# Two packed attentions in one pipeline: moving the casts of the high parts behind the maxima, and the ones-matmuls of the denominators in front of the weighing

## The chip, the core and the metric

The kernel runs on one core of a Trainium2 chip. The metric is the device time of one execution in microseconds (us), median of several runs. The engines are TensorE (PE; its weight loads are shown apart as PEld), VectorE (DVE), ScalarE (ACT), GpSimd (POOL) and SyncE (SP), which here only issues transfers.

## What is computed

The reference is a small two-layer network: a linear attention and two mixtures of experts, then a main attention with 16 heads, and on its context two attentions of 4 heads of width 64 in a row, "causal" and "meta", each over 4 sequences. For the last stage, of which this document speaks, it comes to this:

```python
def _mha(xq, xkv, Win, bi, Wout, bout, nh):            # nh = 4, hd = 64, 1024 tokens
    q, k, v = ...                                       # xq @ Win + bi, by head
    scores = jnp.einsum('bhqd,bhkd->bhqk', q, k) / jnp.sqrt(hd)
    probs = jax.nn.softmax(scores, axis=-1)
    ctx = jnp.einsum('bhqk,bhkd->bhqd', probs, v)
    return ctx.transpose(0, 2, 1, 3).reshape(b, sq, h) @ Wout + bout
...
causal_ctx = _mha(hidden_states, hidden_states, ca_Win, ..., CAUSAL_HEADS)
ctx = ctx * (1.0 - CAUSAL_W) + causal_ctx * CAUSAL_W
meta_ctx = _mha(ctx, ctx, mc_Win, ..., META_HEADS)
ctx = ctx * (1.0 - META_W) + meta_ctx * META_W
return ctx @ Wo + bo
```

## The kernel before

Earlier stages take the first 2570 us; the last stage, `packed_attentions` (L2190), takes the rest. It runs 8 turns (n = 0 to 7: attention 0 with sequences 0 to 3, then attention 1), each of 4 heads (h), each head of 4 steps (t), and a tail. Every engine has its own queue, written out by hand, and walks the same list of steps (`Packed.steps`, L2108); semaphores tie the queues together.

In one step TensorE (its `turn`, L2474) does: four score matmuls in float32r for a block of 128 keys of the head h (`scores`, L2420: high parts, then the rest with the maximum in a spare row), the first half of the step's "tests", four score matmuls for a block of the second half of the head before, the second half of the tests, a projection "unit" of the next sequence where there is one (L2389), and the weighing of the values by the exponentials of the step before (`weigh`, L2427: eight float32 matmuls, 64 columns each, in two halves of the array). Units stand in the second and third step of the heads 1, 2 and 3, in turns 0 to 6.

Tests are what VectorE empties from two small PSUM buffers, `test` (L2383, L2648), which are used in turn: TensorE can begin a test only when the test two before it has been emptied. Four of them in each step are the block products whose row maxima the next head (in the step t = 3 the one after) needs (`maximum`, L2402 and L2659). One in each head is the transposed maxima ("rows", t = 3), one the denominators ("den", L2412): eight matmuls with a matrix of ones, 32 columns each in four quarters of the array, over the sums of the exponentials of the head h - 2; VectorE copies them out (`take_denominators`, L2672), and SyncE carries them through memory and back (L2320). From the output projections of the sequence before there are tests behind the maxima in (2, 2), (2, 3) and (3, 0), and, in attention 1, of the last product in (3, 1) to (3, 3) (`later_tests`, L2104).

VectorE (its `turn`, L2729) does in a step: at t = 3 the joining of the maxima; at t = 0 the casts of the high parts of q and k of the head h + 2 to float32r (`high_parts`, L2653); the tests; at t = 3 the inverse of the denominators; from t = 1 the additions of the exponentials of the two blocks to the sums (`add_early`, `add_late`, L2678 to L2692); at t = 1 the normalising of the head h - 3 (L2700). The last addition for the head h - 2 is in the step t = 3 of the head h - 1.

ScalarE takes the exponentials of both blocks, at t = 0 copies two halves of q and k behind them (`copy_head`, L2577), at t = 1 copies the finished context out of PSUM first. GpSimd (L2618) waits for both the casts (`high_done`) and the copies (`copied`), subtracts twice to get the low parts (`split_head`, L2599), then copies the values of the head into place; in the second head of turns 5 to 7 it also adds a bias to the rows of the output (L2613).

Of the kernel before, what the change touches and what calls it, by code (L numbers as in the profile page):

```python
# [1587 lines left out]
class Main(Turns):  # L1588
# [4 lines left out]
    CONTEXT_AT, INVERT_AT, NORMAL_AT, ROWS_AT = 1, 3, 5, 6  # L1593
# [16 lines left out]
    def tests_at(self, g, t, first, last):  # L1610
        if t < self.ROWS_AT:
            tests = [("max", g + 1, self.early + self.MAXIMA * t + n) for n in range(self.MAXIMA)]
        else:
            tests = [("max", g + 2, self.MAXIMA * (t - self.ROWS_AT) + n) for n in range(self.MAXIMA)]
            if t == self.ROWS_AT:
                tests.insert(self.MAXIMA // 2, ("rows", g + 1, 0))
        if last:
            tests = [x for x in tests if x[1] < GROUPS]
        if t == self.NORMAL_AT and not (first and g == 0):
            tests += [("den", g - 1, chunk) for chunk in range(QC)]  # L1620
        return tests
# [458 lines left out]
class Packed:  # L2080
# [6 lines left out]
    BLOCK = ST // 2  # L2087
    STEPS = MH * BLOCK
    RING = 3
    FIRST_MAX_AT, ROWS_AT, CONTEXT_AT, INVERT_AT, NORMAL_AT = 3, 3, 1, 3, 1  # L2090
    PER_STEP = 4


# [20 lines left out]

    def tests_at(self, h, t, now):
        tests = []
        if t == self.CONTEXT_AT and not (now.first and h < 2):
            tests.append(("den", h - 2, 0))
        if t < self.ROWS_AT:
            ahead = [("max", h + 1, self.PER_STEP * (t + 1) + n) for n in range(self.PER_STEP)]  # L2120
        else:
            ahead = [("rows", h + 1, 0)] + [("max", h + 2, n) for n in range(self.PER_STEP)]
        if not now.tail:
            tests += [x for x in ahead if not (now.last and x[1] >= MH)]
        if not (now.first or now.tail):
            tests += self.later_tests(h, t)
        return tests

    def units_before(self, n):
# [60 lines left out]
def packed_attentions(nc, d, keep):  # L2190
# [20 lines left out]
    with ExitStack() as stack:  # L2211
# [26 lines left out]
        den = m.sb("den", [P, 2, SEQ // P])  # L2238
# [44 lines left out]
        with nc.Block() as block:  # L2283
# [89 lines left out]
            def _(pe):  # L2373
                counts = {}

                def take_unit():

                    c = counts["unit"]
                    wait(pe, unit_used, c.base + c.n - 1)
                    c.next()  # L2380
                    return score[(c.n - 1) % 2]
# [7 lines left out]
                def project(a, n, half):  # L2389

                    tile = take_unit()
                    if n == "v":
                        for t in range(4):
                            for c in range(DC):
                                last = pe.matmul(tile[:, t * DIM:(t + 1) * DIM], xT[:, c, (4 * half + t) * P:(4 * half + t + 1) * P], w["v"][:, a, c, :], start=c == 0, stop=c == DC - 1)  # L2395
                    else:
                        for chunk in range(QC):
                            for c in range(DC):
                                last = pe.matmul(tile[:, chunk_at(chunk)], w[n][:, a, c, half * P:(half + 1) * P], xT[:, c, chunk_at(chunk)], start=c == 0, stop=c == DC - 1)  # L2399
                    last.then_inc(unit_done, 1)  # L2400
# [73 lines left out]
                def turn(now):  # L2474
                    n, plan, before = now.n, plans[now.before[0]], now.before[0]
                    counts["unit"] = Count(plan.units_before(n))
                    counts["test"] = Count(plan.tests_before(n), parity=plan.parity(n))
                    for s, (h, t, fresh, old, units, tests) in enumerate(plan.steps(now)):
                        if t == 0 and fresh:
                            pe.wait_ge(max_in, (n * MH + h + 1) * 16)  # L2480
                        tests = list(tests)
                        split = (len(tests) + 1) // 2
                        if fresh:
                            scores(h, t)
                        for x in tests[:split]:
                            do_test(n, before, *x)
                        if old:
                            scores((h - 1) % MH, t + BLOCK)
                        for x in tests[split:]:
                            do_test(n, before, *x)  # L2490
                        for unit in units:
                            if unit == ("q", 0):
                                pe.wait_ge(xT_in, n * 16 + 32)
                            project(now.next[0], *unit)
                        if s > 0:
                            g, u = divmod(s - 1, BLOCK)
                            parts = [(g, u)] * (not now.tail) + [((g - 1) % MH, u + BLOCK)] * (not (now.first and g == 0))
                            weigh((s, n * MH + g), parts, plan.exps(now, s - 1)[1])
                        elif not now.first:
                            weigh((s, n * MH - 1), [(MH - 1, BLOCK - 1), (MH - 2, ST - 1)], plan.units_before(n))  # L2500
# [144 lines left out]
            def _(dve):  # L2645
# [13 lines left out]
                def maximum(u):  # L2659
                    dve.tensor_reduce(neg_max_half[:, u // QC, u % QC:u % QC + 1], take_test()[:, :], AX.X, ALU.max, negate=True).then_inc(test_used, 1)  # L2660

                def maxima_joined():
                    dve.drain()
                    dve.tensor_tensor(neg_max[:, :], neg_max_half[:, :, 0], neg_max_half[:, :, 1], ALU.min).then_inc(neg_max_ready, 1)
                    dve.drain()
# [40 lines left out]
                def do_test(n, before, kind, x, y):  # L2706

                    if kind == "max":
                        maximum(y)
                    elif kind == "rows":  # L2710
                        maxima_rows(n * MH + x)
                    elif kind == "den":
                        take_denominators(n * MH + x)
                    elif kind == "out":
                        if (x, y) == (0, 0):
                            dve.wait_ge(residual_in, n * 16)
                        at = mixed[:, x, chunk_at(y)]
                        dve.scalar_tensor_tensor(at, take_test()[:, :], bias_out[:, before[0], x:x + 1], at, ALU.add, ALU.add).then_inc(test_used, 1)
                        if ("out", x, y) == plans[0].outs[-1]:
                            dve.drain().then_inc(mixed_ready, 1)  # L2720
                    else:
                        if x == 0:
                            dve.wait_ge(x1_biased, before[1] + 1)
                        at = x1[:, 2 * x:2 * x + 2, :].rearrange("p t n -> p (t n)")
                        dve.scalar_tensor_tensor(at, take_test()[:, :], META_SCALE, at, ALU.mult, ALU.add).then_inc(test_used, 1)
                        if x == plans[1].finals - 1:
                            dve.drain().then_inc(rows_ready, 1)

                def turn(now):  # L2729
                    n, first, last, plan = now.n, now.first, now.last, plans[now.before[0]]  # L2730
                    counts["test"] = Count(plan.tests_before(n), parity=plan.parity(n))
                    for s, (h, t, fresh, old, units, tests) in enumerate(plan.steps(now)):
                        number = n * MH + h
                        has_den = not (first and h < 2)
                        if t == Packed.ROWS_AT and fresh and not (last and h + 1 == MH):
                            maxima_joined()
                        if t == 0 and fresh and not (last and h >= 2):
                            high_parts((h + 2) % MH, plan.units_before(n) if h == 0 else plan.exps(now, s - 1)[1])
                        for x in tests:
                            do_test(n, now.before, *x)  # L2740
                        if t == Packed.INVERT_AT and has_den:
                            invert(number - 2)
                        if fresh and t > 0:
                            add_early(h, t, plan.exps(now, s)[0], number)
                        if old and t > 0:
                            add_late((h - 1) % MH, t + BLOCK, plan.exps(now, s)[1], number - 1)
                        if t == Packed.NORMAL_AT and not (first and h < 3):
                            normalise((h - 3) % MH, number - 3, now.attention if h == 3 else now.before[0])
# [155 lines left out]
```

## Time and profile before

| | us |
|---|---|
| median of 3 runs (lowest, highest) | 3695.44 (3692.11, 3699.65) |
| the profiled execution | 3692.97 |
| its span | 3691.2 |
| busy in the span: PE, DVE, ACT, POOL | 3013.8, 2372.3, 1326.5, 856.8 |
| last stage: from about 2570 to the end | 1121 |

A matmul's end in the records is modelled, and neighbours overlap, so for TensorE the starts are read. "issue" is idle time in which the engine waited for nothing that the profile shows. The weighing closes each step on TensorE, so the distance between two starts of L2436 is the length of a step.

### The profile page before, as it was taken

What the parts mean: (1) busy time and instruction counts of PE and PEld (TensorE: products, weight loads), DVE (VectorE), ACT (ScalarE), POOL (GpSimd) and SP (SyncE); (2) the same over time, 40 slices, a digit from 0 to 9 for tenths busy, and PEclk for the clock granted to TensorE, in tenths of its full rate; (3) what the DMA queues carried; (4) which work ended last, traced back from release to release, by engine and by line L of the source; (5) the groups of instructions that cost most, each with busy time, mean ns of one, the idle gap of its engine ahead of it and who ended that gap; (6) DMA issues with size and microseconds to landing.
All of it is one profiled execution on the core that took longest, in us unless ns stands there. A gap on an engine that the chain in (4) does not pass through costs nothing. (4 is left out here: it accounts for less than half of the span.)

```text
span 3691.2 us, 45117 instructions
## 1 busy us (share of the span) xinstructions
PE 3013.8 (82%) x14970; PEld 1709.3 (46%) x14971; DVE 2372.3 (64%) x3826; ACT 1326.5 (36%) x1575; POOL 856.8 (23%) x530
## 2 busy tenths in 40 slices
PE   7814888845998996798799899896999999998986
PEld 4402677645998995122223222221444444444443
DVE  4567676545666664677677676783676666676673
ACT  2100211121443432155455455454343344343331
POOL 1200566512554443010110111000211111121110
PEclk9855899957999998599999899997999999999998
DMA  3100343351222223403303312301010011011011
GB/s 118 69 30 6 79 90 81 52 191 59 51 57 76 56 33 68 72 12 60 67 9 55 69 37 28 59 5 49 12 33 16 35 44 44 10 56 55 6 44 58
DMA packets 121862, 189.35 MB, mean 51 GB/s; under 512 B 35453, under 2 KB 85650, under 8 KB 115280
## 3 DMA queue, kind: packets, MB, share of 16 engines
q1 hardware_dynamic: 94960, 152.80, 16.1%
q0 software_dynamic: 26752, 34.64, 5.9%
q8 instruction: 84, 1.38, 0.2%
q14 instruction: 66, 0.54, 0.1%
HBM read 124.65 MB, written 61.08 MB: 50 GB/s over the span
## 5 line engine op out<-in xcount | busy, mean ns | idle before, releaser
L2015 DVE TENSOR_REDUCE main_neg_max_half<-main_test 128x1 f32<-128x512 f32 x1024 | 652.1, 685 | 235.8 <-PE main_test L1838 222.0
L1945 ACT ACTIVATE main_probs<-main_score 128x1024 f32<-128x1024 f32 x512 | 501.0, 1022 | 433.9 <-PE main_score L1853 433.4
L1838 PE MATMUL main_test<-main_k_stack,main_q_stack 96*128 96x512 bf16 x1024 | 385.9, 409 | 112.5 <-DVE main_neg_max_half L2015 70.0
L2541 ACT ACTIVATE packed_probs<-packed_score 128x1024 f32<-128x1024 f32 x256 | 262.3, 1024 | 443.7 <-PE packed_score L2424 440.6
L2660 DVE TENSOR_REDUCE packed_neg_max_half<-packed_test 128x1 f32<-128x512 f32 x512 | 332.3, 686 | 96.1 <-PE packed_test L2405 88.1
L1853 PE MATMUL main_score<-main_q_stack,main_k_stack 98*128 98x512 bf16 x1024 | 311.8, 388 | 19.8 <-ACT main_mod L1929 6.0
L1838 PEld LDWEIGHTS main_test<-main_k_stack,main_q_stack 96*128 96x128 bf16 x1024 | 85.8, 98 | 520.0 <-DVE main_neg_max_half L2015 460.7
L1865 PE MATMUL main_acc<-main_probs,main_v 128*32 128x512 f32 x2048 | 279.6, 615 | 5.9 <-DVE main_context L2007 4.3
L2405 PE MATMUL packed_test<-packed_k_a,packed_q_a 128*128 128x512 f32 x512 | 213.2, 457 | 84.3 <-DVE packed_neg_max_half L2660 63.0
L2436 PE MATMUL packed_acc<-packed_probs,packed_v 128*64 128x512 f32 x1024 | 260.5, 616 | 0.0
L2605 POOL TENSOR_TENSOR packed_q_a<-packed_raw_q,packed_q_a 64x1024 fp32r<-64x1024 f32 x32 | 75.9, 2372 | 680.3 <-ACT packed_k_a L2581 679.5
L2423 PE MATMUL packed_score<-packed_q_a,packed_k_a 128*128 128x512 f32 x512 | 217.7, 425 | 0.3 <-DMA packed_q_b<-scratch_head_max 0.3
L2424 PE MATMUL packed_score<-packed_q_b,packed_k_b 128*128 128x512 f32 x512 | 202.8, 396 | 0.0
L1383 ACT ACTIVATE ffn_hT<-ffn_up,ffn_bias,ffn_scale 128x256 f32<-128x256 f32 x288 | 145.3, 561 | 155.1 <-PE ffn_up L1423 155.0
L2405 PEld LDWEIGHTS packed_test<-packed_k_a,packed_q_a 128*128 128x128 f32 x512 | 97.5, 191 | 197.6 <-DVE packed_neg_max_half L2660 121.4
L1853 PEld LDWEIGHTS main_score<-main_q_stack,main_k_stack 98*128 98x128 bf16 x1024 | 95.9, 99 | 140.8 <-issue 32.8
L2423 PEld LDWEIGHTS packed_score<-packed_q_a,packed_k_a 128*128 128x128 f32 x512 | 96.7, 189 | 123.1 <-issue 71.6
L1337 POOL DMA_INDIRECT scratch_x<-ffn_result,ffn_add_token x72 | 121.9, 1693 | 73.8 <-DVE ffn_result L1496 61.4
L1704 POOL CAST main_parts<-main_proj 128x1024 bf16<-128x1024 f32 x14 | 14.6, 1040 | 515.0 <-DVE main_proj L1998 508.0
L1328 POOL DMA_INDIRECT ffn_rows<-scratch_xn,ffn_gather_token x76 | 80.4, 1058 | 210.5 <-DVE ffn_gather_token L1470 197.4
L2436 PEld LDWEIGHTS packed_acc<-packed_probs,packed_v 128*64 128x64 f32 x1024 | 64.8, 137 | 135.6 <-issue 130.0
L774 ACT ACTIVATE ffn_act_h<-ffn_up_w 128x512 f32<-128x512 f32 x64 | 37.1, 590 | 233.0 <-PE ffn_up_w L804 233.0
(398 smaller groups left out, 6418.4 us busy)
## 6 DMA issues: line engine op xcount, KB each, us to landing
keep_ffn_w_raw<-in_l_w SPq DMA_DIRECT2D x16, 1024.0 KB, 6.0
keep_ffn_w_raw<-in_l_w SPq DMA_DIRECT2D x24, 512.0 KB, 4.5
main_q_stack<-scratch_q_parts SPq DMA_DIRECT2D x48, 256.0 KB, 9.9
main_k_stack<-scratch_k_parts SPq DMA_DIRECT2D x48, 256.0 KB, 19.3
packed_rden<-scratch_rden SPq DMA_DIRECT2D x32, 256.0 KB, 3.5
scratch_q_parts<-main_parts SPq DMA_DIRECT2D x8, 768.0 KB, 4.0
scratch_k_parts<-main_parts SPq DMA_DIRECT2D x8, 768.0 KB, 6.0
scratch_xn<-linattn_xn SPq DMA_DIRECT2D x4, 1024.0 KB, 6.6
```

What stands on the lines that cost most here:

```text
L1383: act.activation(hT[:, t, :], up[t // 2][:, t % 2 * WIDE:(t % 2 + 1) * WIDE], ACT.Silu, bias=bias1[n][:, t:t + 1], scale=scale1[n][:, t:t ...
L1838: pe.matmul(take_test()[:, :], q_stack[0:STACK, h, t * P:(t + 1) * P], k_stack[0:STACK, h, chunk_at(chunk)], start=True, stop=True).then_i ...
L1853: last = pe.matmul(tile[:, chunk_at(chunk)], k_stack[0:STACK + MAX_PARTS, h, t * P:(t + 1) * P], q_stack[0:STACK + MAX_PARTS, h, chunk_at( ...
L1865: last = pe.matmul(acc[32 * j:32 * j + 32, chunk_at(chunk)], v[:, t, g * GROUP + j, :], probs[t % 2][j][:, chunk_at(chunk)], start=t == 0, ...
L1945: act.activation(probs[t % 2][j][:, :], take_unit()[:, :], ACT.Exp).then_inc(unit_used, 1)
L2015: dve.tensor_reduce(neg_max_half[:, x // QC, x % QC:x % QC + 1], take_test()[:, :], AX.X, ALU.max, negate=True).then_inc(test_used, 1)
L2405: pe.matmul(take_test()[:, :], q_a[:, h, t * P:(t + 1) * P], k_a[:, h, chunk_at(chunk)], start=True, stop=True).then_inc(test_done, 1)
L2423: pe.matmul(tile[:, chunk_at(chunk)], k_a[:, h, t * P:(t + 1) * P], q_a[:, h, chunk_at(chunk)], start=True, stop=False)
L2424: last = pe.matmul(tile[:, chunk_at(chunk)], k_b[:, h, t * P:(t + 1) * P], q_b[:, h, chunk_at(chunk)], start=False, stop=True)
L2436: last = pe.matmul(acc[own(h), chunk_at(chunk)], v[:, t, h, :], probs[h % 2][t % RING][:, chunk_at(chunk)], start=t == 0, stop=t == ST - 1 ...
L2541: act.activation(probs[h % 2][t % RING][:, :], take_unit()[:, :], ACT.Exp).then_inc(unit_used, 1)
L2660: dve.tensor_reduce(neg_max_half[:, u // QC, u % QC:u % QC + 1], take_test()[:, :], AX.X, ALU.max, negate=True).then_inc(test_used, 1)
```

## The change

In the plan of the tests the denominators move from the step t = 1, where they were the first test, to the step t = 0, where they are the last. TensorE takes them off the end of the list and issues them behind the units, directly in front of the weighing. VectorE takes the tests of a step before the casts of the high parts, so that at t = 0 it reduces the maxima, copies the denominators and then casts. No operation is added or taken away. `FIRST_MAX_AT` was not used.

```diff
-    FIRST_MAX_AT, ROWS_AT, CONTEXT_AT, INVERT_AT, NORMAL_AT = 3, 3, 1, 3, 1
+    ROWS_AT, DEN_AT, CONTEXT_AT, INVERT_AT, NORMAL_AT = 3, 0, 1, 3, 1
...
     def tests_at(self, h, t, now):
         tests = []
-        if t == self.CONTEXT_AT and not (now.first and h < 2):
-            tests.append(("den", h - 2, 0))
...
         if not (now.first or now.tail):
             tests += self.later_tests(h, t)
+        if t == self.DEN_AT and not (now.first and h < 2):
+            tests.append(("den", h - 2, 0))
         return tests
...
                         tests = list(tests)
+                        beside_weighing = [tests.pop()] if tests and tests[-1][0] == "den" else []
                         split = (len(tests) + 1) // 2
...
                             project(now.next[0], *unit)
+                        for x in beside_weighing:
+                            do_test(n, before, *x)
                         if s > 0:
...
                             maxima_joined()
+                        for x in tests:
+                            do_test(n, now.before, *x)
                         if t == 0 and fresh and not (last and h >= 2):
                             high_parts((h + 2) % MH, plan.units_before(n) if h == 0 else plan.exps(now, s - 1)[1])
-                        for x in tests:
-                            do_test(n, now.before, *x)
                         if t == Packed.INVERT_AT and has_den:
```

## Rows read from the trace of the kernel before

**Rows 1.** Table of stretches: us, busy (instructions) PE, PEld, DVE, ACT, POOL, clock, DMA.

```profile
2930.00:3060.00 130.00, 118.83 (x442) 58.02 (x442) 87.77 (x126) 52.26 (x51) 21.43 (x12) 0.99 0.10 33
```

**Rows 2.** List of waits from 2600 to 3630 us: total, times, longest.

```profile
PEld packed_test L2405 <- DVE packed_neg_max_half L2660: 121.4, 154, 4.5
...
DVE packed_den_rows L2675 <- PE packed_test L2417: 105.0, 30, 5.1
...
PEld packed_test L2405 <- DVE packed_den_rows L2675: 21.4, 29, 0.8
```

**Rows 3.** Timeline, turn 5, first head, t = 0: start, us, operation, [idle before, releaser].

```profile
3243.92 0.68 DVE L2656 CAST packed_q_a<-packed_raw_q 64x1024 fp32r<-64x1024 f32 x1
...
3245.12 2.56 DVE L2660 TENSOR_REDUCE packed_neg_max_half<-packed_test 128x1 f32<-128x512 f32 x4
...
3245.85 0.19 PEld L2405 LDWEIGHTS packed_test<-packed_k_a,packed_q_a 128*128 128x128 f32 x1 [1.60 <-DVE packed_neg_max_half L2660]
...
3246.45 0.19 PEld L2405 LDWEIGHTS packed_test<-packed_k_a,packed_q_a 128*128 128x128 f32 x1 [0.41 <-DVE packed_neg_max_half L2660]
...
3246.88 1.94 PE L2436 MATMUL packed_acc<-packed_probs,packed_v 128*64 128x512 f32 x8
```

**Rows 4.** Timeline of the same head, t = 1 and t = 2.

```profile
3248.16 2.37 POOL L2605 TENSOR_TENSOR packed_q_a<-packed_raw_q,packed_q_a 64x1024 fp32r<-64x1024 f32 x1 [25.00 <-ACT packed_k_a L2581]
...
3249.87 0.62 PE L2417 MATMUL packed_test<-packed_sum_early,packed_ones 128*32 128x512 f32 x2
...
3250.68 2.36 POOL L2607 TENSOR_TENSOR packed_k_b<-packed_raw_k,packed_k_a 64x1024 fp32r<-64x1024 f32 x1
3250.87 0.19 PEld L2405 LDWEIGHTS packed_test<-packed_k_a,packed_q_a 128*128 128x128 f32 x1 [0.84 <-issue]
...
3251.12 0.69 DVE L2675 COPY packed_den_rows<-packed_test 128x512 f32<-128x512 f32 x1 [3.44 <-PE packed_test L2417]
...
3253.80 1.94 PE L2436 MATMUL packed_acc<-packed_probs,packed_v 128*64 128x512 f32 x8
...
3254.76 1.22 DVE L2684 TENSOR_TENSOR packed_sum_early<-packed_probs,packed_probs 128x1024 f32<-128x1024 f32 x1
...
3258.40 2.57 DVE L2660 TENSOR_REDUCE packed_neg_max_half<-packed_test 128x1 f32<-128x512 f32 x4
...
3260.18 1.94 PE L2436 MATMUL packed_acc<-packed_probs,packed_v 128*64 128x512 f32 x8
```

**Rows 5.** Timeline of turn 4, second head (with projections): the weighings of t = 0, 1, 2.

```profile
3145.57 1.94 PE L2436 MATMUL packed_acc<-packed_probs,packed_v 128*64 128x512 f32 x8
...
3155.74 1.94 PE L2436 MATMUL packed_acc<-packed_probs,packed_v 128*64 128x512 f32 x8
...
3159.09 2.68 DVE L2660 TENSOR_REDUCE packed_neg_max_half<-packed_test 128x1 f32<-128x512 f32 x4 [2.13 <-PE packed_test L2405]
...
3160.78 3.60 PE L2399 MATMUL packed_score<-packed_xT,packed_wk 128*128 128x512 f32 x8
...
3164.30 1.94 PE L2436 MATMUL packed_acc<-packed_probs,packed_v 128*64 128x512 f32 x8
```

**Rows 6.** Chain of waits, turn 5, fourth head, t = 0 and 1: start, us, operation.

```profile
3339.61 0.67 DVE packed_q_a L2656
...
3340.91 0.70 DVE packed_neg_max_half L2660
...
3348.03 1.04 PE packed_test L2417 x8
```

**Rows 7.** Timeline, turn 0, second head: a subtraction and an addition.

```profile
2647.11 2.34 POOL L2607 TENSOR_TENSOR packed_k_b<-packed_raw_k,packed_k_a 64x1024 fp32r<-64x1024 f32 x1
...
2647.80 2.73 DVE L2684 TENSOR_TENSOR packed_sum_early<-packed_probs,packed_probs 128x1024 f32<-128x1024 f32 x1
```

**Rows 8.** Timeline, turn 5, second head: the bias and an addition.

```profile
3279.91 4.51 POOL L2616 TENSOR_TENSOR packed_x<-packed_x,packed_b_o 128x2048 f32<-128x2048 f32 x1
...
3281.23 4.28 DVE L2684 TENSOR_TENSOR packed_sum_early<-packed_probs,packed_probs 128x1024 f32<-128x1024 f32 x1
```

## The prediction, made before the changed kernel was run

> **What bounds the kernel now.** I read the table of stretches first: between 2930 and 3060 us TensorE is busy for 118.83 of 130 us at a granted clock of 0.99, its level of 2.4 GHz, and VectorE for 87.77 [rows 1]. So the last stage is near TensorE's work, and what can be won is TensorE's remaining idle time and its switches. The list of waits names that idle time: weight loads of the maxima's matmuls (L2405) wait 121.4 us for VectorE to empty one of the two `test` buffers and 21.4 us for the copy of the denominators (L2675); that copy itself waits 105.0 us for TensorE, so there VectorE is the one in front [rows 2]. The timeline of one step of each kind then gives the place.
>
> I call T the moment at which VectorE starts the casts of a step t = 0, w0, w1, w2 the starts of the weighing (L2436) that ends the steps t = 0, 1, 2. In the step t = 0 of a head without projections T is 3243.92, the maxima begin at 3245.12, TensorE's third one can load only at 3245.85, after 1.60 us without a load, the fourth at 3246.45, and w0 = 3246.88 [rows 3]. So w0 = T + 2.96: 1.20 for the casts, 1.33 from the first reduction to the fourth matmul, 0.43 for this one. In the step t = 1 the ones-matmuls begin at 3249.87, their copy at 3251.12, and w1 = 3253.80 [rows 4]: 6.92 after w0. In a head with projections w1 is 10.17 after w0 and w2 8.56 after w1; the two steps do the same, but for the ones-matmuls and the normalising [rows 5].
>
> **The change, part by part.** *The casts behind the maxima.* The first reduction of t = 0 starts at T and not at T + 1.20. Reductions follow each other in 0.64 us (four in 2.56), and TensorE's load into the freed buffer comes 0.73 after the start of the reduction that frees it [rows 3]. The fourth maximum is then at T + 1.37.
>
> *The ones-matmuls in front of the weighing.* They take the buffer of the third maximum, so they wait for its reduction: 2 x 0.64 + 0.73 gives T + 2.01. From their start to the next weight load of the full array 1.00 passes (3249.87 to 3250.87) [rows 4]. I take this 1.00 for what the weighing waits, so w0 = T + 3.01, 0.05 later than now: the casts go out of this step and the denominators fill the hole. That price is the first unknown. Below, two rounds of 0.43 (the spacing of the fourth maximum and the weighing) give 0.86; above, 1.00 and one such switch give 1.43. I take 1.00, since the row is that of these very instructions. For 30 moved groups (two heads in the first turn, four in each of seven) the ends are 4 us of gain and 13 us of loss beside my sum.
>
> Rows first: behind the ones-matmuls TensorE's loader is idle for 0.84 us by "issue" before a full-array load [rows 4]. The Trainium skill, "TensorEngine Tiling (Array Packing)", Key Properties, says that a change of the tiling mode drains TensorE; 32 and 64 columns are two modes, so by it the neighbours would not share a mode, and a drain would stay between them. By that rule the upper end above would hold, and the gain would be 13 us smaller.
>
> *The step t = 1 without them.* It becomes the step t = 2 of the same head: four maxima, two score groups, the unit, the weighing, 8.56 in place of 10.17 [rows 5], a gain of 1.61. VectorE must be free for the first maximum 3.35 us after the weighing starts (3159.09 after 3155.74) [rows 5]; at t = 1 it has finished the casts by then, as they end about w0 + 2.4 (next part). Less the 0.05 of t = 0: 1.56 per head with projections. In a step without a unit the unit's 3.52 (3160.78 to 3164.30 [rows 5]) comes off: 5.0 in place of 6.92.
>
> *Who is delayed by the later casts.* They come behind four reductions and the copy of the denominators, which starts 1.25 after the ones-matmuls [rows 4]: T + 3.26. Copy and drain take about 0.85, the casts 1.28, so they end at T + 5.4, w0 + 2.4, and GpSimd starts its subtractions at T + 5.6. Today it starts at 3248.16, T + 4.24, on ScalarE's copy, and its two instructions end at 3253.04 [rows 4], 4.88 later; they will end at T + 10.5. Their first reader, the maxima of t = 3, comes after w2 = T + 16.3 [rows 4], so that costs nothing. SyncE's two transfers of the denominators are issued a step earlier; they were due only at t = 3.
>
> But VectorE's additions are not free while GpSimd subtracts: an addition begun at 2647.80 under a subtraction that ended at 2649.45 took 2.73 us instead of 1.22, that is to its end and 1.1 more; one begun at 3281.23 under GpSimd's 4.51 us instruction took 4.28 [rows 7, 8]. Today the additions of t = 1 start at 3254.76, behind both subtractions [rows 4]. After the change they are due 0.96 after w1 as now (3254.76 after 3253.80 [rows 4]), in a step of 5.0: w0 + 6.0 = T + 9.0. That lies under the second subtraction, which ends at T + 10.5: 1.5 us of hold. Then GpSimd's copy of the values gets in between the two additions, 0.6 more. From the start of the additions to the next maximum VectorE needs 3.64 (3254.76 to 3258.40 [rows 4]). It is free at T + 9.0 + 1.5 + 0.6 + 3.64 = T + 14.7; today it is at 3258.40 = T + 14.48.
>
> *What this leaves per head.* With projections, the maxima of t = 2 are due at w0 + 8.56 + 3.35 = w0 + 11.9 and VectorE is free at w0 + 11.7: hidden, with 0.2 us to spare. So the 1.56 stays, in 18 heads without other changes (the second head of turns 1 to 4, the third and fourth of turns 0 to 6): 28.1 us. The fourth heads of turns 1 to 6 have an output projection at t = 0 behind the maxima; there the casts cost 1.30 (3339.61 to 3340.91) and the ones-matmuls 1.04 [rows 6], 0.3 more gain each: 1.8 us. In the first head of a turn, without projections, w2 today waits for VectorE: its maxima start at 3258.40 and w2 = 3260.18 [rows 4]. As VectorE is free no earlier than before, the 1.9 us that TensorE wins at t = 1 are lost at t = 2: 7 heads x 0. In the second head of turns 5 to 7 GpSimd adds the bias behind the subtractions (4.51 us [rows 8]); it ends 1.3 us later than today, and VectorE's remaining operations take turns with it: 3 x 1.3 = 3.9 us of loss. The last two heads of the last turn have no casts; what t = 1 saves there, t = 0 pays, 0.5 us of gain in all.
>
> The sum: 28.1 + 1.8 - 3.9 + 0.5 = 26.5 us. The profiled execution took 3692.97 us, 1.77 outside its span of 3691.2; the sum gives 3666.5. The median of the runs, 3695.44, lies 2.5 above it, so I say 3667.
>
> **The rivals.** *No hold.* GpSimd might end before the additions ask, or give way between two instructions. For it: in the steady turns of this trace no addition meets a subtraction, so the hold is taken from the first turn and from the bias. Then the first heads keep 11.5 - 9.6 = 1.9 us less 0.05 (7 x 1.85 = 13) and the bias heads lose no more than now and win about 1.5 (5.4 + 3.9 - 0.9 = 8): 3667 - 21 = 3646.
>
> *The front place is dear.* The weighing stands behind the ones-matmuls in TensorE's order, and these behind a reduction; with 1.43 in place of 1.00 every moved group costs 0.43 more: 3680.
>
> *Nothing is left.* VectorE's chain through the steps, and not TensorE's, sets the heads with projections too, as it does in the first heads. Then each head wins what the first ones win, about nothing, and the time stays at 3693 to 3697. Against it: VectorE is idle for 2.13 us before the maxima of t = 2 [rows 5].
>
> *Slower: the additions lose their turn twice.* Place: t = 1 of every head with casts. If the port goes back to GpSimd for another whole subtraction (2.37 us, rows 4) before the first addition, VectorE is free 2.4 later than I reckon, at T + 17.1. A head with projections then has 1.56 - 2.2, a first one loses 2.4, a bias head 3.7: 18 x 0.64 + 7 x 2.4 + 3 x 3.7 - 2.3 = 37 us of loss, 3732. It decides from about 1.1 us beyond my T + 14.7. Against it: at 2647.80 one addition waited for one instruction only [rows 7].
>
> **How the numbers follow.** My forecast has a chance of 0.52, no hold 0.16, the dear front 0.17, nothing left 0.08, slower 0.07. A measurement of this kernel can tell about 0.2% from no change, 7.4 us: faster 0.85, same 0.08, slower 0.07. The range takes in no hold and the dear front, with the bounds of the ones-matmuls: 3644 to 3686, and leaves out the last two cases and the edges.
>
> **What the profile would show.** Right: casts behind the copy of the denominators; w1 - w0 of about 8.6 with a projection and 5.0 without, w0 - T near 3.0; the wait of L2405 for L2675 gone; the first early additions (L2684, two `probs` in) at some 2.7 us instead of 1.22 in the steady turns; in first heads w2 - w1 grown from 6.4 to about 8.2. No hold: those additions stay at 1.22. Dear front: w0 - T of 3.4. Slower: additions of 4 us and more, and idle time before the third maximum of t = 2. The prediction is wrong above all if the hold is another, or if w0 moves.

## The result, and the profile after

The changed kernel takes 3673.81 us (median of 6 runs, 3669.38 to 3681.64); the kernel before, run beside it on the same chip, 3701.63 (6 runs, 3692.11 to 3713.34). The ratio is 0.9927, with a 95% interval of 0.9904 to 0.9949: 27.8 us less. The prediction said 3667, which is 28.4 below the median of before known then, 3695.44; its own sum is 26.5, counted from the profiled execution. The time came out 6.8 us above the forecast, mostly because the median of the kernel before, with three more runs, is 6.2 us higher.

The profiled execution took 3678.91 us with a span of 3677.2. From the first weighing to the last, its last stage takes 991.30 us and that of before 1015.98: 24.7 less. What lies outside the last stage is the same code, but took 3 to 14 us less in the one profiled run of before than in all the others here (2675.2 of its span; 2685.9 after), so I compare last stages, not spans.

The starts of the weighing (L2436) give each head's four steps, t = 0 to 3. By kinds of heads, in us:

| heads | before | after | difference | forecast |
|---|---|---|---|---|
| 12 with projections (second head of turns 1 to 4, third of turns 0 to 6, fourth of turn 0) | 414.55 | 391.28 | -23.3 | -18.7 |
| fourth heads of turns 1 to 6 | 216.20 | 202.79 | -13.4 | -11.2 |
| 7 first heads (turns 1 to 7) | 182.15 | 190.00 | +7.9 | 0 |
| 3 bias heads (second of turns 5 to 7) | 95.36 | 101.84 | +6.5 | +3.9 |
| last two heads of turn 7 | 56.12 | 53.72 | -2.4 | -0.5 |
| first steps and tail | | | +0.1 | 0 |
| sum | | | -24.7 | -26.5 |

The sum lies 1.8 us from the forecast, but its parts do not: 39.1 us were won where 30.4 were forecast, and 14.3 lost where 3.9 were forecast.

The list of waits of the kernel after from 2610 to 3615 us, in the last stage (total us, times, longest):

```profile
PEld packed_test L2405 <- DVE packed_neg_max_half L2663: 108.3, 148, 7.0
...
DVE packed_den_rows L2678 <- PE packed_test L2417: 19.9, 30, 1.2
```

Against [rows 2], the copy of the denominators (now L2678) waits 19.9 us in place of 105.0, and TensorE no longer waits for that copy. Its wait for the maxima fell only from 121.4 to 108.3, and its longest one, both times in the bias head of turn 7, grew from 4.5 to 7.0: new holes have opened elsewhere.

The timeline of the kernel after, turn 5, first head, t = 0 to 2 (start, us, operation, idle before and releaser), the head of [rows 3, 4]:

```profile
3229.97 2.56 DVE L2663 TENSOR_REDUCE packed_neg_max_half<-packed_test 128x1 f32<-128x512 f32 x4
3232.20 0.62 PE L2417 MATMUL packed_test<-packed_sum_early,packed_ones 128*32 128x512 f32 x2 [0.39 <-DVE packed_neg_max_half L2663]
3233.19 1.94 PE L2436 MATMUL packed_acc<-packed_probs,packed_v 128*64 128x512 f32 x8
3233.43 0.69 DVE L2678 COPY packed_den_rows<-packed_test 128x512 f32<-128x512 f32 x1 [0.90 <-PE packed_test L2417]
3234.34 0.69 DVE L2659 CAST packed_q_a<-packed_raw_q 64x1024 fp32r<-64x1024 f32 x1 [0.22 <-issue]
3235.87 2.40 POOL L2608 TENSOR_TENSOR packed_q_a<-packed_raw_q,packed_q_a 64x1024 fp32r<-64x1024 f32 x1 [23.11 <-DVE packed_k_a L2660]
3238.31 1.94 PE L2436 MATMUL packed_acc<-packed_probs,packed_v 128*64 128x512 f32 x8
3238.41 2.36 POOL L2610 TENSOR_TENSOR packed_k_b<-packed_raw_k,packed_k_a 64x1024 fp32r<-64x1024 f32 x1
3239.13 2.72 DVE L2687 TENSOR_TENSOR packed_sum_early<-packed_probs,packed_probs 128x1024 f32<-128x1024 f32 x1
3241.07 1.26 POOL L2614 COPY packed_v<-packed_v_raw 128x512 f32<-128x512 f32 x1 [0.30 <-issue]
3244.69 1.98 DVE L2663 TENSOR_REDUCE packed_neg_max_half<-packed_test 128x1 f32<-128x512 f32 x3
3245.43 1.39 PE L2405 MATMUL packed_test<-packed_k_a,packed_q_a 128*128 128x512 f32 x2 [2.69 <-DVE packed_neg_max_half L2663]
3246.75 3.26 PE L2436 MATMUL packed_acc<-packed_probs,packed_v 128*64 128x512 f32 x8
```

With T = 3229.97, VectorE is free for the maxima of t = 2 at T + 14.72. The early addition lies under GpSimd's second subtraction and takes 2.72 us [1.22 in rows 4]. TensorE, done with its scores, sits idle for 2.69 us before the third maximum of t = 2.

The table of stretches of the kernel after (us; busy and count of PE, PEld, DVE, ACT, POOL; granted clock of TensorE; DMA share, GB/s): the steps t = 1 and 2 of turn 4, second head; t = 2 and 3 of turn 5, first head; t = 2 of the bias heads of turns 5 and 6.

```profile
3137.19:3145.73 8.54, 8.54 (x32) 4.09 (x28) 7.07 (x9) 4.33 (x5) 5.67 (x3) 1.00 0.02 2
3145.73:3154.29 8.56, 8.56 (x30) 4.10 (x29) 7.62 (x9) 3.17 (x3) 0.41 (x1) 1.00 0.00 0
...
3238.31:3246.75 8.44, 5.65 (x21) 2.76 (x20) 8.29 (x8) 2.46 (x3) 3.62 (x2) 0.96 0.80 302
3246.75:3253.52 6.77, 6.54 (x22) 2.95 (x21) 4.91 (x8) 1.38 (x2) 0.00 (x0) 0.80 0.00 1
...
3269.05:3282.59 13.54, 10.25 (x29) 4.85 (x28) 11.99 (x10) 3.16 (x3) 5.98 (x2) 0.87 0.00 1
...
3406.02:3421.04 15.02, 11.77 (x30) 5.33 (x29) 11.98 (x10) 3.17 (x3) 5.97 (x2) 0.77 0.00 0
```

The first pair is the gain: with a projection t = 1 is now as long as t = 2 [10.17 and 8.56 in rows 5]. The rest is the loss. In the kernel before, the idle time ahead of the third maximum of t = 2 and the stretches t = 2 and 3 of the same first head were:

```profile
3259.14 1.10 PE L2405 MATMUL packed_test<-packed_k_a,packed_q_a 128*128 128x512 f32 x2 [0.89 <-DVE packed_neg_max_half L2660]
```

```profile
3253.80:3260.18 6.38, 5.38 (x22) 2.66 (x21) 6.32 (x8) 2.60 (x3) 0.15 (x1) 1.00 0.85 322
3260.18:3266.27 6.09, 5.65 (x22) 2.66 (x21) 5.04 (x9) 1.41 (x2) 0.00 (x0) 1.00 0.03 2
```

The step t = 3 is the same work after the change and takes 6.77: behind the idle time TensorE's granted clock is 0.80, so part of the step ran at 1.2 GHz and not at 2.4.

### The profile page after: what moved, and what is told of

Its sections match the earlier page's. It is cut to its first block and busy times, and to the rows that moved or that the text cites. A ratio compares the mean times of both kernels' runs of the same rounds, so it can differ in the third digit from the quotient of the medians.

```text
span 3677.2 us, 45117 instructions
## 1 busy us (share of the span) xinstructions
PE 3026.3 (82%) x14970; PEld 1727.0 (47%) x14971; DVE 2416.0 (66%) x3826; ACT 1327.0 (36%) x1575; POOL 871.3 (24%) x530
## 5 line engine op out<-in xcount | busy, mean ns | idle before, releaser
L2436 PE MATMUL packed_acc<-packed_probs,packed_v 128*64 128x512 f32 x1024 | 266.1, 628 | 0.0
L2405 PEld LDWEIGHTS packed_test<-packed_k_a,packed_q_a 128*128 128x128 f32 x512 | 98.6, 193 | 143.6 <-DVE packed_neg_max_half L2663 108.3
L2436 PEld LDWEIGHTS packed_acc<-packed_probs,packed_v 128*64 128x64 f32 x1024 | 66.0, 140 | 155.3 <-issue 153.4
```

Source lines behind the costliest of these rows:

```text
L2405: pe.matmul(take_test()[:, :], q_a[:, h, t * P:(t + 1) * P], k_a[:, h, chunk_at(chunk)], start=True, stop=True).then_inc(test_done, 1)
L2436: last = pe.matmul(acc[own(h), chunk_at(chunk)], v[:, t, h, :], probs[h % 2][t % RING][:, chunk_at(chunk)], start=t == 0, stop=t == ST - 1 ...
```

## The experiments

My theory after this result: the change gains what the steps said; the late casts move GpSimd's subtractions under the additions, and this hold has a second price, a fall of TensorE's clock in the step behind the idle time it makes. The rivals: the ones-matmuls in front of the weighing are what costs in the first heads; or the longer t = 3 is the hold itself.

Ratios are against the kernel before on the same chip, with 95% intervals; the last stage is that of one profiled execution.

| kernel | median us | ratio | last stage |
|---|---|---|---|
| after, again | 3677.00 | 0.9918 (0.9903 to 0.9933) | 988.67 |
| casts alone | 3671.75 | 0.9900 (0.9884 to 0.9917) | 979.99 |
| ones-matmuls alone | 3701.56 | 0.9980 (0.9969 to 0.9990) | 1017.91 |
| casts before the copy | 3657.84 | 0.9858 (0.9841 to 0.9874) | 968.26 |
| idle time filled | 3669.05 | 0.9894 (0.9878 to 0.9911) | 984.36 |
| late bias | 3656.86 | 0.9859 (0.9838 to 0.9881) | 971.21 |
| both | 3642.77 | 0.9829 (0.9813 to 0.9846) | 956.05 |
| late GpSimd (one run) | 3691.47 | | 1000.74 |

By the medians each kernel gains 2 to 10 us more on the kernel before than by the last stage. The profiled execution of before, 3692.97 us, is shorter than its medians here, 3701.63 to 3709.46, so its last stage of 1015.98 may be short as well.

**The casts alone.** VectorE takes the tests first, and the ones-matmuls stay at t = 1 (against the kernel before):

```diff
-                        if t == 0 and fresh and not (last and h >= 2):
-                            high_parts(...)
                         for x in tests:
                             do_test(n, now.before, *x)
+                        if t == 0 and fresh and not (last and h >= 2):
+                            high_parts(...)
```

> The kernel before with the casts behind the tests of the step t = 0, and the denominators left where they were, first in t = 1. T is where VectorE could begin the casts. My theory (each part acts through the third and fourth maximum of t = 0, and GpSimd's subtractions hold VectorE's additions only when they are started late): the fourth maximum at T + 1.37, w0 = T + 1.8 in place of T + 2.96, t = 1 as long as before; the casts end at T + 3.9, ScalarE's copies still release GpSimd, so it starts about T + 4.3 as before and holds nothing for longer than 0.3 us. Gain 1.16 per head with a projection (18), about 0.9 in the first heads (7), nothing in the three bias heads: 28 us, ratio 0.9925, as much as the whole change. Rival (the gain of the change comes from taking the ones-matmuls out of t = 1, the casts only make room): half of the change or less, under 13 us, ratio 0.9965 or more.

The ratio is 0.9900: 38 us less, where 28 were expected. Its last stage is 8.7 us shorter than the shorter of the two profiled ones of the whole change (979.99 and 988.67), though the intervals of the ratios overlap. In turn 5, first head, T = 3225.81 and w0 = 3227.58, so w0 = T + 1.77. The early first additions are almost free, and the first heads end at 175.3 us (before 182.15, after 190.0). Groups by line and form (total, mean ns of one, idle), the early first additions of this kernel:

```profile
L2684 DVE TENSOR_TENSOR packed_sum_early<-packed_probs,packed_probs 128x1024 f32<-128x1024 f32 x32 | 44.3, 1384 | 0.4
```

and of the kernel after:

```profile
L2687 DVE TENSOR_TENSOR packed_sum_early<-packed_probs,packed_probs 128x1024 f32<-128x1024 f32 x32 | 75.7, 2366 | 0.4
```

So the casts carry the gain. Putting the ones-matmuls in front adds 4.1 us of gain in the 12 heads with projections (395.41 to 391.28) and 4.7 in the fourth heads (207.47 to 202.79), and costs 14.7 in the first heads (175.30 to 190.00) and 5.4 in the bias heads (96.44 to 101.84).

**The ones-matmuls alone.** The changed kernel with the casts back in front of the tests:

```diff
-                        for x in tests:
-                            do_test(n, now.before, *x)
                         if t == 0 and fresh and not (last and h >= 2):
                             high_parts(...)
+                        for x in tests:
+                            do_test(n, now.before, *x)
```

> The changed kernel with the casts back in front of the tests; the ones-matmuls stay in front of the weighing of t = 0. My theory: w0 = T + 1.2 + 3.0 to 3.2, so t = 0 is 1.2 to 1.4 longer than before and t = 1 1.6 to 1.8 shorter: 0.3 us per head with a projection. GpSimd starts at T + 4.3 again, the additions ask at T + 10.2 and are not held (1.22 us each); the first heads gain 0.6. Some 10 us in all, ratio 0.997. Rival (place of the ones-matmuls carries the gain): 20 us or more, ratio under 0.9945.

The ratio, 0.9980, is near what was expected; the profile is not, as the last stage is 1.9 us longer than before. Which of the two is nearer the truth stays open. The fourth heads of turns 1 to 6 grew from 216.2 to 221.2. The timeline of turn 1, fourth head, t = 0 of this kernel, and its stretch:

```profile
2831.10 0.69 DVE L2659 CAST packed_q_a<-packed_raw_q 64x1024 fp32r<-64x1024 f32 x1
...
2833.17 0.50 PE L2405 MATMUL packed_test<-packed_k_a,packed_q_a 128*128 128x512 f32 x1 [2.14 <-DVE packed_neg_max_half L2663]
```

```profile
2827.50:2839.10 11.60, 9.46 (x33) 4.37 (x32) 8.09 (x12) 4.16 (x4) 0.48 (x1) 0.85 0.10 25
```

Behind 2.14 us of idle time under the casts the step runs at 0.85 and takes 11.60 us, where the changed kernel needs 8.52. It is so in all six of these heads: 11.43 to 11.62 us at 0.85, against 8.88 to 8.99 at 1.00 before. With the casts in front, the idle time under them costs more than its length. That the clock ate the rest of the expected gain is read from these steps and not shown; no run filled this hole.

**The casts before the copy of the denominators.** VectorE reduces the maxima, casts, and then copies:

```diff
                         for x in tests:
+                            if x[0] == "den":
+                                continue
                             do_test(n, now.before, *x)
                         if t == 0 and fresh and not (last and h >= 2):
                             high_parts(...)
+                        for x in tests:
+                            if x[0] == "den":
+                                do_test(n, now.before, *x)
```

> The changed kernel with the casts between the four reductions and the copy of the denominators on VectorE; TensorE is left as it is. My theory (hold): the casts end at T + 3.85 instead of T + 5.4, GpSimd starts about T + 4.3 and its second subtraction ends at T + 9.2, when the additions ask at T + 9.0: the early additions (L2684, two probs in) fall from 2.5 to about 1.4 us. w0 as in the changed kernel or 0.1 later. The first heads lose their idle time at t = 2 in part, their t = 3 is 6.1 again: 26.8 - 28.4 us become some 25. The bias heads stay long. 44 us less than the kernel before, ratio 0.988. Rival (VectorE's own chain sets the first heads, whoever holds it): additions shorter, but the first heads stay at 26.8 us or more, and the time within 5 us of the changed kernel, ratio 0.992.

The timeline of this kernel, turn 5, first head, and then its stretches: t = 2 and 3 of that head, and t = 2 of the bias head:

```profile
3229.47 2.38 POOL L2608 TENSOR_TENSOR packed_q_a<-packed_raw_q,packed_q_a 64x1024 fp32r<-64x1024 f32 x1 [22.40 <-ACT packed_k_a L2584]
3232.00 2.37 POOL L2610 TENSOR_TENSOR packed_k_b<-packed_raw_k,packed_k_a 64x1024 fp32r<-64x1024 f32 x1
3234.38 1.21 DVE L2687 TENSOR_TENSOR packed_sum_early<-packed_probs,packed_probs 128x1024 f32<-128x1024 f32 x1
```

```profile
3233.58:3240.21 6.63, 5.39 (x22) 2.65 (x21) 6.57 (x8) 2.44 (x3) 2.19 (x2) 1.00 0.99 387
3240.21:3246.31 6.10, 5.65 (x22) 2.66 (x22) 5.04 (x9) 1.41 (x2) 0.00 (x0) 1.00 0.03 2
...
3261.82:3272.71 10.89, 8.79 (x29) 4.09 (x29) 10.69 (x9) 3.17 (x3) 4.70 (x1) 1.00 0.00 1
```

GpSimd waits for ScalarE's copy again, as before the change, and its second subtraction ends at 3234.37, just as the addition begins: 1.21 us. The first heads fall to 172.8 us with the ones-matmuls where the change puts them, so these are not what costs there. The 12 heads with projections and the fourth heads keep their gain (391.31 and 202.73). The bias heads, expected to stay long, fell too, from 101.84 to 93.7: in turns 5 and 6 their t = 2 takes 10.89 us at a clock of 1.00.

**The idle time filled.** In the first heads TensorE issues the second score group of t = 2 four times, so the same values are computed again in its idle time; nothing is left out:

```diff
-                def scores(h, t):
+                def scores(h, t, times=1):
...
-                    for chunk in range(QC):
+                    for chunk in [c for _ in range(times) for c in range(QC)]:
...
-                            scores((h - 1) % MH, t + BLOCK)
+                            scores((h - 1) % MH, t + BLOCK, 4 if (h, t) == (0, 2) and fresh else 1)
```

> The changed kernel with TensorE's idle time at t = 2 of the seven first heads filled: the second group of score matmuls is issued four times over, each time from start, into the same buffer (2.8 us more of matmuls, same values). If the idle time lets the clock fall and the slow t = 3 behind it is that clock: t = 2 stays at 8.2 to 8.5 us, the granted clock of t = 3 goes from 0.67 to 0.85 up to 1.00 and t = 3 from 6.4 to 7.9 down to 6.1 us; 5 us less than the changed kernel, ratio 0.991; the three bias heads, not filled, keep their 12.3 to 15.0 us and their low clock at t = 2. If t = 3 is slow because VectorE is late there: t = 3 stays at 6.4 to 7.9 us, and t = 2 may grow.

Stretches of this kernel: t = 2 and 3 of turn 5, first head, and t = 2 of the bias heads of turns 5 and 6:

```profile
3227.74:3235.91 8.17, 8.07 (x34) 4.92 (x33) 8.11 (x8) 2.42 (x3) 3.62 (x2) 1.00 0.85 329
3235.91:3242.00 6.09, 5.63 (x23) 2.67 (x22) 5.04 (x9) 1.45 (x3) 0.00 (x0) 1.00 0.03 2
...
3257.51:3272.18 14.67, 11.40 (x30) 5.26 (x29) 11.99 (x10) 3.16 (x3) 5.98 (x2) 0.77 0.00 1
...
3395.02:3408.89 13.87, 10.51 (x29) 4.69 (x28) 11.99 (x10) 3.17 (x3) 5.98 (x2) 0.88 0.00 0
```

This tells the hold and the clock apart. The hold is unchanged: the early first additions take 75.8 us in all (75.7 after), and t = 2 is no shorter than VectorE's 8.11. Yet t = 3 is 6.05 to 6.12 us in all seven first heads at a clock of 1.00, where it was 6.35 to 7.93 after and 6.06 to 6.11 before. More work on TensorE made these heads faster: they fell from 190.0 to 183.0 us, and the last stage from 991.30 and 988.67 to 984.36; the intervals of the ratios still overlap. The bias heads, not filled, stayed at a low clock. The Trainium skill, "TensorE: Matmul & The Clock Gate", Part 1, says that the lower clock is the array's default and that activity is what releases it; this pair of runs agrees (0.80 and 1.00 in the same step).

**After, again, and the late bias.** The changed kernel was run once more without an edit beside the kernels that follow:

> The changed kernel as it is, as the mark for the next three on one chip. About 0.9925 of the kernel before; the last stage from the first to the last weighing some 991 us, with a low granted clock in the step t = 3 of first heads and t = 2 of the three bias heads in most places, though not the same ones.

It gives 0.9918 with the same heads, but for the steps at a low clock: t = 2 of the bias head of turn 6 is

```profile
3404.62:3417.98 13.36, 10.09 (x29) 4.77 (x29) 11.99 (x10) 3.17 (x3) 5.99 (x2) 0.87 0.00 0
```

against 15.02 and 13.87 in the same step of the two kernels above, with the same 11.98 to 11.99 us on VectorE. So up to 1.7 us of such a step come and go with the clock alone. To take the hold away there, GpSimd starts the bias only behind the last of VectorE's additions of the step:

```diff
-                def bias_rows(sequence):
+                def bias_rows(sequence, added=None):
+                    if added is not None:
+                        pool.wait_ge(late_added, added)
...
-                            bias_rows(now.before[1])
+                            bias_rows(now.before[1], ADDS * (n * MH) + 2)
```

> The changed kernel, with GpSimd's bias in the second head of turns 5 to 7 made to wait until VectorE has done the late addition of t = 2, so that it runs while VectorE waits for the maxima of t = 3. My theory (the bias holds the normalising for 5.5 us, TensorE then stands idle and its clock falls): normalising 1.22 us again, t = 2 of these heads 8.54 in turns 5 and 6 instead of 13.5 and 15.0; in turn 7, which has no projection, about 8.2 instead of 12.4. 16 us less than the changed kernel (15 to 17). Rival (the bias costs its 4.5 us wherever it stands, as VectorE has two-input work all the time): it is only moved to t = 3 or to t = 0 of the next head, which grow by 3 us or more; less than 6 us in all.

The timeline of the kernel after, turn 5, second head, t = 2:

```profile
3269.49 5.53 POOL L2619 TENSOR_TENSOR packed_x<-packed_x,packed_b_o 128x2048 f32<-128x2048 f32 x1
3270.53 5.58 DVE L2707 SCALAR_TENSOR_TENSOR packed_heads<-packed_context,packed_rden 64x1024 f32<-64x1024 f32 x1
...
3276.77 1.40 PE L2405 MATMUL packed_test<-packed_k_a,packed_q_a 128*128 128x512 f32 x2 [3.29 <-DVE packed_neg_max_half L2663]
```

and of the kernel with the late bias, with its stretch:

```profile
3268.38 1.21 DVE L2709 SCALAR_TENSOR_TENSOR packed_heads<-packed_context,packed_rden 64x1024 f32<-64x1024 f32 x1
...
3275.39 4.57 POOL L2621 TENSOR_TENSOR packed_x<-packed_x,packed_b_o 128x2048 f32<-128x2048 f32 x1 [8.02 <-DVE packed_sum_late L2697]
```

```profile
3266.90:3275.44 8.54, 8.52 (x29) 4.09 (x29) 7.69 (x10) 3.16 (x3) 0.52 (x2) 1.00 0.00 1
```

The normalising falls from 5.58 us to 1.21 and the step from 13.54 to 8.54, as long as one with a projection and no hold. The three bias heads take 85.6 us in place of 101.8: 16.2 off, or 13.9 against the second profile of the changed kernel (99.5). How much of this is the hold and how much the clock, this run doesn't part.

Its first heads, which this edit doesn't touch, show that the clock doesn't fall each time. They have the idle time of the changed kernel, 2.47 to 2.73 us in one piece; but in the turns 2, 3 and 7 both steps ran at 1.00, t = 2 in 7.96 to 8.16 us and t = 3 in 6.04 to 6.10, as in the filled kernel and without its added matmuls. The other four had a clock of 0.76 to 0.85 at t = 3, and 6.36 to 7.10 us. The stretch t = 3 of turn 2:

```profile
2877.13:2883.23 6.10, 5.65 (x23) 2.67 (x22) 5.04 (x9) 1.41 (x2) 0.00 (x0) 1.00 0.00 1
```

**GpSimd late, VectorE early.** To tell the place of the casts from the moment at which GpSimd starts, VectorE keeps the order of the casts before the copy, and GpSimd waits besides for ScalarE's copy of the context, about T + 6.3 (edit on top of that kernel):

```diff
                     pool.wait_ge(copied, number + 1)
+                    if not isinstance(number, int) or number >= 4:
+                        pool.wait_ge(context_ready, number - 3)
```

> The casts between the reductions and the copy, as in the run that did this alone, but GpSimd's subtractions also wait for ScalarE's copy of the context at t = 1, w0 + 3.1, T + 6.3, though their inputs are ready at T + 4.2. My theory (hold, by the time at which GpSimd starts, not by where the casts stand): the second subtraction ends at T + 11.2, the early addition asked at T + 9.0 is held again, to over 2.5 us (3.3), the additions and the normalising end at T + 15.3; first heads' t = 2 at 8.8 to 9.1 us with a fallen clock at t = 3, that is 27.5 us or more against 24.7, and the last stage 990 to 1005 us. Rival (the early casts themselves brought the gain): stays within 4 us of 968.

The timeline of turn 5, first head, of this kernel, and its stretch t = 3:

```profile
3244.11 2.38 POOL L2610 TENSOR_TENSOR packed_q_a<-packed_raw_q,packed_q_a 64x1024 fp32r<-64x1024 f32 x1 [22.84 <-ACT packed_context L2572]
3246.63 2.37 POOL L2612 TENSOR_TENSOR packed_k_b<-packed_raw_k,packed_k_a 64x1024 fp32r<-64x1024 f32 x1
3246.80 3.28 DVE L2689 TENSOR_TENSOR packed_sum_early<-packed_probs,packed_probs 128x1024 f32<-128x1024 f32 x1
```

```profile
3254.99:3261.61 6.62, 6.38 (x23) 2.95 (x22) 4.94 (x9) 1.39 (x2) 0.00 (x0) 0.83 0.00 1
```

The loss is back: the additions take 3.28 us, the first heads 195.5 in all, and t = 3 runs at 0.83. VectorE's own order was not the cause; GpSimd's start is.

**Both.** Casts before the copy, and the late bias: the two diffs above together.

> The casts between the reductions and the copy, and the late bias, in one kernel. If the two costs are independent, the last stage takes 968 less 3 x 3 to 6 us, some 955 us: 2.3 for each of turns 5 and 6 (t = 2 from 10.89 to 8.54) and some 5 in turn 7; 36 us less than the changed kernel, ratio to the kernel before 0.983. No step with a low granted clock is left before the tail.

Stretches of this kernel: t = 2 and 3 of turn 5, first head, t = 2 of the bias head, and 2700 to 3600 us; then the last one's counterpart of the kernel after.

```profile
3227.64:3234.27 6.63, 5.40 (x21) 2.65 (x20) 6.57 (x8) 2.45 (x3) 2.20 (x2) 1.00 1.01 384
3234.27:3240.36 6.09, 5.64 (x22) 2.66 (x22) 5.05 (x9) 1.41 (x2) 0.00 (x0) 1.00 0.06 16
...
3255.87:3264.39 8.52, 8.52 (x29) 4.09 (x28) 6.39 (x9) 3.17 (x3) 0.02 (x1) 1.00 0.01 3
...
2700.00:3600.00 900.00, 852.03 (x3236) 428.32 (x3234) 644.98 (x900) 374.11 (x361) 178.51 (x85) 1.00 0.12 39
```

```profile
2700.00:3590.00 890.00, 828.12 (x3081) 414.68 (x3079) 669.86 (x877) 358.44 (x346) 173.94 (x84) 0.98 0.11 36
```

It takes 3642.77 us (3639.71 to 3651.62), 0.9829 of the kernel before and the fastest of all; the last stage, expected at some 955 us, takes 956.05. The clock of the stage is 1.00, and TensorE is busy for 94.7% of the stretch (852.03 of 900, with the tail in it), after the change alone for 93.0% (828.12 of 890, ahead of the tail).

## Why the prediction came out near, and which of its steps failed

**What held.** In the turns 3, 4 and 7 w0 is T + 3.02, forecast T + 3.01; in 1, 2, 5 and 6 it is 0.2 more (in turn 5, 3233.19 is T + 3.22). The ones-matmuls cost what was taken for them: 3232.20 to 3233.19 is 0.99, so the dear front did not come, neither its 0.43 nor more. The full-array row from which the 1.00 was taken was the right neighbour. The drain of which the Trainium skill, "TensorEngine Tiling (Array Packing)", Key Properties, speaks may lie inside the 0.99; the extra switch for which I kept 13 us did not show. w1 - w0 is 8.54 with a projection (forecast 8.56) and 5.12 without (5.0).

**The hold came as forecast.** The casts end at T + 5.7 (forecast 5.4), GpSimd starts at T + 5.9 (5.6) and ends its second subtraction at T + 10.8 (10.5); the addition asks at T + 9.2 (9.0) and takes 2.72 us (2.7); VectorE is free at T + 14.72 (14.7). w2 - w1 in the first heads is 7.98 to 8.45 (about 8.2), of which the clock has a part: with the idle time filled it is 7.97 to 8.17. The rival without a hold fell with the early additions, 2.37 us on average in the changed kernel; the casts before the copy are that rival as a kernel of its own. The slower rival would have needed additions of 4 us and more; its other sign, idle time before the third maximum of t = 2, did come, but with VectorE free at T + 14.72 and not at T + 17.1.

**The step that failed** is "the 1.9 us that TensorE wins at t = 1 are lost at t = 2: 7 heads x 0", and with it the 3 x 1.3 of the bias heads. It balanced the waits and ended there. It did not ask what the 1.9 us become at t = 2: idle time of TensorE, 2.48 to 2.69 us in one piece where the timeline of before has 0.88 to 1.00 at the same place, and behind it a lower clock. Over the seven first heads t = 1 won 12.17 us, t = 2 gave back 13.27, t = 0 1.2, and t = 3, which the change doesn't touch, 5.5: 7.85 in all. With the idle time filled t = 3 gave back nothing and t = 2 1.5 us less; 0.85 was left, the forecast's zero. So the clock cost 7.0 us of the 7.85: this the filled kernel shows. In the bias heads the loss was 6.5 where 3.9 were forecast, but only 4.2 in the second profile of the same kernel; a low clock is in the rows there too, but its share wasn't measured apart.

**The term that was mis-sized** is 18 x 1.56 with the 0.3 for the fourth heads: 29.9 us forecast, 36.7 measured. Some 3.3 of the difference belong to the profile of before: the step t = 1 of the second heads of turns 2 and 3 took

```profile
2887.03:2899.07 12.04, 11.56 (x38) 4.46 (x37) 6.43 (x10) 3.76 (x4) 5.33 (x3) 0.86 0.01 1
...
3016.84:3028.67 11.83, 11.45 (x37) 4.46 (x37) 6.34 (x9) 3.86 (x4) 5.34 (x3) 0.86 0.02 3
```

in place of the 10.16 to 10.37 of the other heads with the same work: at 0.86 the kernel before paid for its clock, too, and I had read only a head that didn't. The rest, 3.5, is about 0.2 a head. The last two heads of turn 7 won 2.4 instead of 0.5, as one step t = 2 of theirs fell from 12.05 us, at a clock of 0.86, to 10.21 at 1.00.

So the total came near by luck, as two errors of opposite sign met: 6.8 and 1.9 us more won, 10.4 more lost. The mechanism of the hold was right; the price that TensorE's clock puts on idle time was missing on both sides.

## What to carry to other kernels

When a reordering moves a wait into another step, price the step behind the new idle time as well, at the granted clock that the stretches show behind idle times of that length: a balance of waits that comes to zero can still lose. Where one engine's result starts another one that competes for the same port, order by that: the casts belonged in front of the copy, which nobody was waiting for, and the bias behind the additions. And undo the parts one at a time before keeping a two-part change: here, by the profiled last stages, one part alone was worth some 9 us more than both.

## What the runs showed of the hardware

A hold between VectorE and GpSimd is to the end of the other's instruction, and not a slower rate: the held VectorE operations end 1.08 to 1.09 us after GpSimd's instruction ends, whatever they waited (3241.85 after 3240.77 in the kernel after, 3250.08 after 3249.00 with the late GpSimd, 3276.11 after 3275.02 under the bias), against 1.21 to 1.22 when free. The Trainium skill, "SBUF — State Buffer", "SBUF: two separate sides", puts it as an exclusive lock that whoever starts first keeps for the whole instruction; the rows agree. It works the other way as well: GpSimd's bias, 4.51 us in [rows 8], began at 3269.49 in the changed kernel, while VectorE was in an addition that the next operation followed at 3270.53, and took 5.53.

The dearest surprise is how little idle time it took: 2.47 to 2.69 us once in a head of 27 lowered the clock for the step after it to 0.67 to 0.85, in all seven first heads in both profiles of the changed kernel, and 12 more score matmuls in each of these heads, whose results nobody needs, gained 7 us. Left open: why the same idle time left the clock at 1.00 in three of seven first heads with the late bias, why w0 is 0.2 us later in the turns 1, 2, 5 and 6, which run inside loops, and why only two second heads of the kernel before ran at 0.86.
